# Transposing the other half's normalised chunks by DMA instead of on TensorE, in a layer with attention and routed experts

**Profiler page.** The page is one execution under the profiler, slowest core; times in us unless marked ns, Lnnn a source line. Parts: engine busy times, 40 slices in busy tenths (PEclk is TensorE's granted clock), DMA queues, the critical chain, the costliest instruction groups (busy, mean ns, idle before and its releaser), DMA issues.

```text
span 1098.0 us, 13995 instructions; the slowest of 8 cores (1094.9 to 1098.0 us)
## 1 busy us (share of the span) xinstructions
PE 1036.1 (94%) x4964; PEld 482.4 (44%) x5064; DVE 363.7 (33%) x576; ACT 386.7 (35%) x369; POOL 43.7 (4%) x86
## 2 busy tenths in 40 slices
PE   1488999999999999999999999999999999999998
PEld 1254444444444444444444444444444444444443
DVE  3146325333333433333343333333444421110111
ACT  3257515334433543333354334334555520000000
POOL 2000010000000000000000000000000000000000
PEclk9989999999999999999999999999999999999999
DMA  9955024120201422020242202027200745666621
GB/s 214 226 176 179 14 42 81 33 39 1 39 16 32 69 39 39 1 39 1 39 78 39 39 1 39 1 39 154 39 1 1 116 113 129 151 153 153 134 58 68
DMA packets 21522, 77.53 MB, mean 71 GB/s; under 512 B 2768, under 2 KB 2768, under 8 KB 19408
## 3 DMA queue, kind: packets, MB, share of 16 engines
q0 software_dynamic: 11808, 43.03, 22.9%
q1 hardware_dynamic: 5040, 25.21, 7.1%
q10 hardware_dynamic: 4608, 8.39, 2.1%
HBM read 111.26 MB, written 8.39 MB: 109 GB/s over the span
## 4 chain that ended last, share of the span: by engine, by line
PE 92%; DMA 3%; ACT 2%; issue 1%; DVE 1%; POOL 0%; ACTq 0%; DVEq 0%; POOLq 0%
PE FB L537 20%; PE FB L543 15%; PE FB L540 10%; PE AV L580 10%; PE SC L564 10%; PE SC L629 5%; PE FB L629 5%; PE FB L620 4%; PE FB L493 4%; PE SC L620 4%; DMA v<-ar 3%; PE FB L549 2%; PE SC L475 1%; DVE st_s L281 1%; ACT v L419 1%
## 5 line engine op out<-in xcount | busy, mean ns | idle before, releaser
L451 ACT ACTIVATE p<-SC,cst_s 128x1024 bf16<-128x1024 f32 x256 | 284.5, 1114 | 391.2 <-PE SC L564 350.5
L537 PE MATMUL FB<-xn_s,wk 128*128 128x512 bf16 x1000 | 236.4, 379 | 1.9 <-DVE v L344 0.6
L543 PE MATMUL FB<-wv_s,xn_s 128*128 128x512 bf16 x756 | 178.7, 379 | 0.6
L379 DVE TENSOR_TENSOR sum<-sum,p 128x1024 bf16<-128x1024 bf16 x224 | 154.0, 688 | 41.0 <-ACT p L451 31.2
L580 PE MATMUL AV<-p,v 128*128 128x512 bf16 x502 | 150.1, 379 | 4.3 <-ACT p L451 3.8
L537 PEld LDWEIGHTS FB<-xn_s,wk 128*128 128x128 bf16 x1024 | 100.2, 98 | 121.2 <-issue 0.7
L564 PE MATMUL SC<-q,k 128*128 128x512 bf16 x503 | 150.1, 379 | 1.4 <-DVE q L342 0.9
L540 PE MATMUL FB<-xn_s,wq 128*128 128x512 bf16 x500 | 123.4, 379 | 0.7
L543 PEld LDWEIGHTS FB<-wv_s,xn_s 128*128 128x128 bf16 x768 | 75.1, 98 | 90.6
L340 DVE CAST k<-FB 128x512 bf16<-128x512 f32 x64 | 44.3, 692 | 176.4 <-PE FB L537 176.4
L344 DVE CAST v<-FB 128x512 bf16<-128x512 f32 x48 | 33.2, 692 | 147.2 <-PE FB L543 147.2
(11 more groups left out here) (75 smaller groups left out, 605.8 us busy)
## 6 DMA issues: line engine op xcount, KB each, us to landing
attn_s<-x SPq DMA_DIRECT2D x16, 1024.0 KB, 6.9
wv_s<-wv POOLq DMA_DIRECT2D x16, 512.0 KB, 14.9
wk<-wk POOLq DMA_DIRECT2D x16, 512.0 KB, 6.2
wq<-wq POOLq DMA_DIRECT2D x16, 512.0 KB, 8.2
v<-xr SPq DMA_DIRECT2D x16, 512.0 KB, 4.9
y<-v ACTq DMA_DIRECT2D x32, 256.0 KB, 2.9
wv_s<-wb POOLq DMA_DIRECT2D x10, 512.0 KB, 7.0
wv_s<-wo POOLq DMA_DIRECT2D x6, 512.0 KB, 9.3
```

The lines of the kernel that those rows point to most:

```text
L379: v.tensor_add(sum_s[h % 2], sum_s[h % 2], p_s[n % NP]).then_inc(p_sum, 1)
L451: s.activation(p_s[n % NP], SC[n % 2], AF.Exp, bias=cst_s[:, 2:3], scale=SCALE).then_inc(p_ex, 1)
L537: m = t.matmul(fbank(n), lhsT=wk_s[a % 2][:, c * DH:(c + 1) * DH], rhs=xn(c)[:, b * NB:(b + 1) * NB], start=(c == 0), stop=(c == ND - 1))
L543: m = t.matmul(fbank(n), lhsT=xn(c)[:, b * 128:(b + 1) * 128], rhs=wv_s[:, c * NB:(c + 1) * NB], start=(c == 0), stop=(c == ND - 1))
```

**Old kernel.**

- time, median of 3 runs: 1099.91 us (1097.81 to 1170.95)
- the profiled execution: 1099.6 us, span 1098.0 us (cores 1094.9 to 1098.0)
- PE busy: 1036.1 us, 94% of the span
- DVE / ACT busy: 363.7 us (33%) / 386.7 us (35%)
- DMA queues: 77.53 MB, mean 71 GB/s
- start of the last value matmul of the opening phase (L493): 132.7 us
- granted TensorE clock, 8 cores: 0.997 to 1.000

**Computes.**

```python
def reference(x, Wq, Wk, Wv, Wo, W_base, b_base, router_W, A, Bw):   # x: (4, 2048, 2048) f32
    xn = _layernorm(x)
    # attention: 16 heads of 128, softmax over 2048 keys
    q, k, v = heads(xn @ Wq.T), heads(xn @ Wk.T), heads(xn @ Wv.T)
    attn = softmax(q @ k.T * SCALE) @ v
    # base projection plus the low-rank term of one of 8 experts for each token
    base = xn @ W_base.T + b_base
    e = argmax(softmax(xn @ router_W.T))
    delta = ((xn @ A[e].T) @ Bw[e].T) * 2.0
    return x + attn @ Wo.T + base + delta
```

**Patch.** For chunks 8 to 15 TensorE's transposes and both copies from PSUM go away. ScalarE, after writing a chunk into its staging tile, issues one DMA transpose from the staging tile straight into `xn_s` (512 KB, 16 blocks of 128 x 128). A new pair of semaphores, one for each staging tile, tells when it has landed. ScalarE waits on it before it writes the staging tile again, and TensorE waits on it before the values of the chunk. For chunks 8 and 9 the wait for the staging tile is still the one for TensorE's transposes.

```diff
@@ -184,6 +184,7 @@
 
         cst_ok, bn_ok, mv_ok, ln1_ok, rs_ok, nr_ok, xt_ok = [sem(n) for n in (
             "cst_ok", "bn_ok", "mv_ok", "ln1_ok", "rs_ok", "nr_ok", "xt_ok")]
+        ld_xt = [sem(f"ld_xt{i}") for i in range(2)]
         tr_mm, xa_ok, xb_ok, v_mm, v_ev, ar_mm, ar_ev = [sem(n) for n in (
             "tr_mm", "xa_ok", "xb_ok", "v_mm", "v_ev", "ar_mm", "ar_ev")]
         mask_ok, hmt_ok = sem("mask_ok"), sem("hmt_ok")
@@ -299,7 +300,7 @@
             for tc in range(NT + 2):
                 if tc < NT:
                     stats(tc)
-                if 1 <= tc <= NT:
+                if 1 <= tc <= NTC:
                     xn_half(tc - 1)
                 if 2 <= tc < NTC + 2:
                     ar_copy(tc - 2)
@@ -414,10 +415,19 @@
 
             def center(tc):
                 s.wait_ge(nr_ok, tc + 1)
-                if tc >= 2:
+                if 2 <= tc < NTC + 2:
                     s.wait_ge(tr_mm, 2 * (tc - 1))
+                elif tc >= 2:
+                    s.wait_ge(ld_xt[tc % 2], 16 * ((tc - NTC) // 2))
                 s.activation(xt_s[tc % 2], xst[tc % NX], AF.Identity, bias=nr_s[:, tc:tc + 1],
                              scale=rs_s[:, 2 * tc + 1:2 * tc + 2]).then_inc(xt_ok, 1)
+
+            def turn(tc):
+
+                s.wait_ge(xt_ok, tc + 1)
+                s.dma_start_transpose(
+                    out=xn_s.rearrange("p (c t) -> p c t", c=ND)[:, :, tc * 128:(tc + 1) * 128],
+                    in_=xt_s[tc % 2]).then_inc(ld_xt[tc % 2], 16)
 
             def v_copy(tc):
                 s.wait_ge(v_mm, tc + 1)
@@ -426,10 +436,12 @@
             for tc in range(NT + 2):
                 if tc < NT:
                     rstd(tc)
-                if 1 <= tc <= NT:
+                if 1 <= tc <= NTC:
                     xn_half(tc - 1)
                 if tc < NT:
                     center(tc)
+                if NTC <= tc < NT:
+                    turn(tc)
                 if tc >= 2:
                     v_copy(tc - 2)
 
@@ -483,10 +495,12 @@
                     if own:
                         t.wait_ge(ar_ev, tc - 1)
                 for c in range(ND):
-                    if c == 0:
+                    if own and c == 0:
                         t.wait_ge(xa_ok, tc + 1)
-                    if c == 8:
+                    if own and c == 8:
                         t.wait_ge(xb_ok, tc + 1)
+                    if not own and c == 0:
+                        t.wait_ge(ld_xt[tc % 2], 16 * ((tc - NTC) // 2 + 1))
                     if tc == 0 and c % 4 == 0:
                         t.wait_ge(ld_wv[c // 4], 16)
                     lhs = xn(c)[:, tc * 128:(tc + 1) * 128]
@@ -503,7 +517,7 @@
 
             t.wait_ge(ld_eye, 16)
             for tc in range(NT + 1):
-                if tc < NT:
+                if tc < NTC:
                     transposes(tc)
                 if tc >= 1:
                     v_first(tc - 1)
```

**Forecast.** The opening phase was to be bound by transposes landing through two staging tiles: 106 + 4L with L 15 us gives 166 us against 133, 33 us later, less a little overlap; forecast 1130 us, range 1093 to 1185.

**Effect.** The edit cost 1.7% of the run time.

| | before | after |
|---|---|---|
| time, median | 1098.93 us | 1118.26 us |
| ratio after / before | | 1.0173, 95% interval 1.0153 to 1.0193 |
| span of core 5 | 1094.9 us | 1116.3 us |
| last eviction of the opening phase on core 5, start | 129.96 us | 151.36 us |
| range of the same over the eight cores | 129.96 to 133.18 us | 146.45 to 151.36 us |

The kernel is slower by 19.3 us. On core 5, the slowest one after, the opening phase ends 21.4 us later, and the span is 21.4 us longer: all of the loss arises in this phase and passes to the end whole. (The rows shown of before are of core 4; the table compares one core with itself.)

What follows compares the result with a forecast made beforehand.

Steps and rivals of the forecast that it cites:

- the place: Opening phase, up to about 133 us: what it gains or loses should pass nearly whole to the end, TensorE being busy behind it.
- Its chances: Whole kernel, after against before: 0.03 faster, 0.37 within 2%, 0.60 slower.
- the chain that carries the loss: Opening phase, chunks 9, 11, 13, 15: centring waits until the transpose two chunks back landed; end at 166 us, 33 later.
- L: Time from a DMA transpose's issue to its landing in the opening phase, taken as 15 us by estimate; break-even near 6.8 us.
- 106 + 4L us: End of the opening phase: 96 + 3 x (2.1 + L) + L + 3.5 us, against 133 us before.
- lower bound: Landing of the 512 KB transposes: at least the 4.9 us that a plain transfer of the same size takes.
- fast case (1094 us): Opening phase: L about 5 us and an issue costing ScalarE little; chain hides behind the statistics, kernel about 1094 us.
- The gain that was hoped for: Opening phase with promptly landing transposes: chunks every 3.8 to 4.0 us instead of 4.55, phase ending 3 to 7 us earlier.

**Why the prediction was right, and by which wrong step.**

**The main cause.** The kernel is slower by 19.3 us (1118.26 against 1098.93 us), mainly because the issue of each DMA transpose holds ScalarE's instruction stream for 1.3 to 7.3 us (24.9 to 29.0 us for eight over the cores, 27.6 us on core 5, the slowest), and everything for the next chunk stands behind it. ScalarE's evictions (the copies of the values out of PSUM) and standard deviations come late, VectorE waits for the latter (31.5 us on core 5 from 80 us to the phase's end, against 7.7 us before), and then the centring (the writing of the normalised chunk) and TensorE follow. With plain copies of the same size, whose issue takes 0.6 us by the median, the kernel took 1103.9 us, against 1098.24 us before; with plain copies and 20.4 us of idle work on ScalarE, 1115.18 us (ratio 1.0163, interval 1.0145 to 1.0181, against 1.0173 for the change); with the same idle work alone in the kernel before, 1115.16 us in one run, against 1098.41 us. The hold alone is enough for most of the loss, some 17 us; plain copies alone, with a transfer alike in bytes and landing, cost 5.7 us, and added nothing beside the hold. The last 2 to 3 us are not told apart: on core 5 the issues were 2.3 us longer than the hold of the experiment, and the last value products took 1.7 us longer (see the clock).

**Right: the place, the direction and about the size.** The prediction said that the loss would arise in the first 133 us and pass nearly whole to the end. It did: on core 5 both the end of the phase and the span moved by 21.4 us. It gave 1130 us with a range of 1093 to 1185 us; the measured time lies within, with a loss of 19.3 us where 30 us were forecast. Its chances leaned too far: it gave 0.60 to slower by more than 2% and 0.37 to within 2%, and the ratio of 1.0173 belongs to the second.

**Wrong: the chain that carries the loss.** The prediction let the transfer's landing, the time L from issue to landing, pace the phase through the two staging tiles, as 106 + 4L us, and set L to 15 us by estimate, three times a plain transfer of 512 KB (4.9 us). L is the step that failed. It measured 7.4 to 9.5 us beside the loads (chunks 8 to 11, all cores) and 4.2 to 4.6 us behind them (chunks 12 to 15), so that 4.9 us was no lower bound either. With core 5's landings of chunks 9, 11, 13 and 15 (9.3, 8.0, 4.3 and 4.3 us) in place of 4L the formula gives 132 us, no loss at all, where 151 us was measured. After the change ScalarE's centring did not wait for a landing once on any core: on core 5 the centring two chunks on came 12.8 us or more after the issue of a transpose that took 7.8 to 9.3 us to land, and 9.1 us or more after one that took 4.3 us. Where the landing did cost was at TensorE: on core 5's chain of waits chunks 13 and 15 count 4.3 us each, from the start of the issue to the landing that their value products waited for. That the forecast came out near is luck: a landing taken too long stood where the issue, which had no term, made the loss.

**Right in words, not in the sum.** The prediction named that ScalarE's queue has to issue the transposes between its own work, and its fast case (1094 us) asked that the issue cost ScalarE little, but the issue had no term of its own. With one, the sum is: a chunk takes ScalarE 3.9 us beside the issue (eviction, two small activations, the wait for the bias, centring; read off as 112.45 - 102.78 - 5.75 us), plus the issue. With 5.75 us that makes 9.7 us, with 1.38 us 5.3 us. Both are in core 5's timeline: centring starts at 102.78, 112.45 and 122.16 us, then at 127.45 us.

**The gain that was hoped for.** The prediction had 3 to 7 us for a prompt transfer, since VectorE's copy of 0.69 us a chunk goes and VectorE was taken to pace the phase as much as TensorE. The trace does not bear this out: in the chain of waits of the kernel before, 86 to 134 us on its slowest core, TensorE's lines (values L493, transposes L475 and two more) have 84% and VectorE's statistics (L281) 5.2%:

```profile
by line: PE FB L493 63.0%; PE SC L475 15.0%; DVE st_s L281 5.2%; ACT v L419 4.4%; PE AV L499 4.1%; issue 4.0%; PE FB L537 2.2%; ACT xn_s L412 1.0%; ACT rs_s L404 0.6%; DVE mv_s L283 0.6%; DVE ar_s L296 0.1%; ACT rs_s L407 0.1%; DVEq L295 0.
```

With plain copies and no loads beside them a chunk still took 4.52 us, and the kernel took 1097.06 us in one run, within the 1096.29 to 1099.29 us of before on the same chip: no gain is shown. The transposes taken off TensorE (about 1.05 us a chunk) bought so little because ScalarE's stream needs nearly the same 4.5 us for a chunk: two short activations of 0.3 us, 0.48 us of waiting for the bias, the centring of 2.1 us, the issue of 0.6 us and the eviction, with the gaps between them. VectorE had time over there: it waited up to 1.6 us a chunk for ScalarE.

**The clock.** After the change TensorE idles between groups, and the granted clock was 0.70 from 91.2 to 101.1 us of core 5, with TensorE busy for 5.3 of 9.9 us; the full level is 2.4 GHz, the lower 1.2 GHz. The last group of value products took 5.30 us on that core, where it took 3.61 us on cores 1, 2, 3, 4 and 7. The phase of these five still ended 14.5 to 19.4 us later than before; so this is a small addition and not the cause.

**Open.** Why an issue takes 5.4 to 7.3 us for chunks 9 to 11 and 1.3 to 3.1 us for the others is not shown. Loads of 1 MB start at the same moments for chunks 9 to 11, but one also starts beside chunk 8, whose issue took 1.43 to 3.06 us. The transpose before being still under way is not the reason for chunks 10 and 11: on every core it had landed 1.8 us or more before they were issued (chunk 9 was issued 0.5 to 2.5 us before chunk 8 had landed). The loads alone do not lengthen a plain copy's issue: with the idle work behind them, the plain copies were issued beside the same loads in 0.60 to 0.69 us. Without it, every plain issue above 0.70 us, up to 2.4 us, was of a copy issued while the one before still had 3.0 us or more to go. Transposes without the loads, and transposes issued by SyncE, have not been measured.

The Trainium skill, in "DMA: Bandwidth & Descriptors", section "Why a DMA increments its semaphore by 16 and not by 1", in the table on generations of the descriptor hardware, gives 262,144 sequencer cycles for an SBUF to SBUF transpose of 8,192 tiles on the generations before the newest, not counting the transfer, with one push for each tile. The traces agree in kind: a transpose held the issuing queue for 1.33 us at least where a copy of the same bytes held it 0.60 us by the median; no run here shows the size of a tile. The same page of the Trainium skill, in "Latency and other measured facts", gives 261 GB/s as the rate of a DMA transpose in one kernel, by which 512 KB would take 2.0 us by estimate. The shortest landing here is 4.2 us from the start of the issue, so it neither confirms nor refutes this rate.

**What to carry to other kernels.**

A DMA transpose has two prices, the landing and the issue. Here the landing was mostly hidden and the issue was not: read the duration of the issue in the timeline of the issuing engine's queue, and give it a term in that engine's sum for each chunk. Keep it out of a queue that statistics, centring and evictions pass through in order; that a queue with slack would carry it for less is the obvious next thing to try and is not shown here. Before taking work off one engine, lay out what the other engines need for a chunk; here ScalarE's stream was about as long as the round that TensorE had set, so even undisturbed plain copies brought no gain that shows.

**What the hardware showed that was not expected.**

- The issue of one 128 x 2048 bf16 transpose from ScalarE's queue took between 1.33 and 7.30 us over the eight cores; a plain copy of the same tile in 256-byte pieces took 0.60 to 2.38 us.
- The transfers themselves were alike. Over the eight cores the transposes landed in 7.4 to 9.5 us beside loads of 1 MB and in 4.2 to 4.6 us behind them; plain copies issued at about the same distances (the run with idle work) landed in 7.7 to 9.8 us and 4.1 to 4.2 us. On the slowest cores they took 26.4% and, without the idle work, 24.9% of the 16 DMA engines' time from 80 to 160 us.
- Beside loads of 1 MB plain copies of 512 KB issued 4.5 to 10 us apart took up to 12.6 us to land; without the loads, 4.5 to 7 us apart, 4.1 to 5.1 us.
